# A graph layer on one core: signals by eight batches a block in place of one a tile

### Which function is being tuned?

```python
transformed = jnp.einsum('ni,rio->rno', h, weight)        # 16 relations, 256 x 256 each
msg = transformed[rel_type, src] * norm
out = jax.ops.segment_sum(msg, dst, num_segments=h.shape[0])
x = _layernorm(x + out, axis=-1)
```

### What was edited?

The 35 tiles of a block get eight batches, which end at tiles 4, 9, 13, 17, 22, 26, 30 and 34. TensorE raises its signal at the last tile of a batch, VectorE its own after the last spread of a batch, and the gathers of a batch share one semaphore; the waits stand at the first tile of a batch. The last two tiles, whose gather is optional, keep semaphores of their own. `a_hi` and `a_lo` of a group are written by one instruction each. The spread ring grows from 10 to 15, and one setup step of the first block moves from tile 11 to tile 10.

```diff
-    RING = 10
+    RING = 15
-    BATCH = 5
+    BATCH_ENDS = (4, 9, 13, 17, 22, 26, 30, 34)
+    BATCHES = len(BATCH_ENDS)
...
+        def batch_of(t):
+            return next(i for i, end in enumerate(BATCH_ENDS) if t <= end)
+        def batch_at(t):
+            return next((i for i, end in enumerate(BATCH_ENDS) if t == (BATCH_ENDS[i - 1] + 1 if i else 0)), None)
+        def through(t):
+            return batch_of(t) + 1 if t >= 0 else batch_of(t + CT) + 1 - BATCHES
...
-                                            rows_in[t], 16)
+                                            late_in[OPTIONAL.index(t)] if t in OPTIONAL else batch_in[batch_of(t)], 16)
...
-                    if t % BATCH == 0:
-                        wait(pool, tiles_summed, b, CT, t + BATCH - ROWS)
+                    if batch_at(t) is not None:
+                        wait(pool, tiles_summed, b, BATCHES, batch_at(t) + 1 - BATCHES)
...
-                for h in range(KH):
-                    wait(dve, a_upper_made, b, GROUPS * KH, KH * g + h + 1)
-                    at_g = slice(g * GN, (g + 1) * GN)
-                    dve.tensor_tensor(a_lo[:, b % 2, h, :, at_g],
+                wait(dve, a_upper_made, b, GROUPS, g + 1)
+                at_g = slice(g * GN, (g + 1) * GN)
+                dve.tensor_tensor(a_lo[:, b % 2, :, :, at_g],
...
-                        wait(dve, tiles_summed, b, CT, t + 1 - RING)
+                        if batch_at(t) is not None:
+                            wait(dve, tiles_summed, b, BATCHES, through(BATCH_ENDS[batch_of(t)] - RING))
...
+                        if t in BATCH_ENDS:
+                            ins.then_inc(spreads_made, 1)
...
-                wait(act, tiles_summed, b, CT, group_tiles[g][1] + 1)
+                wait(act, tiles_summed, b, BATCHES, through(group_tiles[g][1]))
...
-                for h in range(KH):
-                    act.activation(a_hi[:, b % 2, h, :, g * GN:(g + 1) * GN],
+                act.activation(a_hi[:, b % 2, :, :, g * GN:(g + 1) * GN],
...
-                        wait(pe, spreads_made, b, CT, t + 1)
-                        if t in OPTIONAL:
+                        i = batch_at(t)
+                        if i is not None:
+                            wait(pe, spreads_made, b, BATCHES, i + 1)
+                            sure = 16 * (min(BATCH_ENDS[i] + 1, OPTIONAL[0]) - t)
+                            wait(pe, batch_in[i], b, sure, sure)
+                        if t == OPTIONAL[0]:
                             wait(pe, optional_rows_in, b, 1, 1)
-                        else:
-                            wait(pe, rows_in[t], b, 16, 16)
...
-                        ins.then_inc(tiles_summed, 1)
+                        if t in BATCH_ENDS:
+                            ins.then_inc(tiles_summed, 1)
```

More of the change, by code:

```diff
@@ L94, in build @@
     PAD_DST = 1 << 19
-    assert NB % 2 == 1 and 2 * CT % RING == 0 and 2 * CT % ROWS == 0
-    assert ROWS >= 2 * BATCH and CT % BATCH == 0 and GROUPS % OPEN == 0
+    assert NB % 2 == 1 and ROWS == CT
+    assert BATCH_ENDS[-1] == CT - 1 and GROUPS % OPEN == 0
     assert SROWS * SROW == E and SP * SC == SROWS and NB <= P and TAIL <= E
@@ L114, in build @@
     AHEAD = (2, 2, 2, 2, 2, 1)
-    SEEK_ROW, SEEK_GATHER, SEEK_EDGE, SEEK_TURN, SEEK_TABLE = 2, 5, 10, 11, 13
+    SEEK_ROW, SEEK_GATHER, SEEK_EDGE, SEEK_TURN, SEEK_TABLE = 2, 5, 10, 10, 13
     WEIGHTS_AT = {2 * n + 1: n for n in range(R)}
@@ L323, in build @@
         a_lower_made = sem("a_lower_made")
-        rows_in = [sem(f"rows_in{t}") for t in range(CT)]
+        batch_in = [sem(f"batch_in{i}") for i in range(BATCHES)]
+        late_in = [sem(f"late_in{t}") for t in OPTIONAL]
         weights_in = [sem(f"weights_in{n}") for n in range(2)]
@@ L447, in gather @@
                                         bass.IndirectOffsetOnAxis(ap=index, axis=0)).then_inc(
-                                            rows_in[t], 16)
+                                            late_in[OPTIONAL.index(t)] if t in OPTIONAL else batch_in[batch_of(t)], 16)
             def confirm():
-                for t, arrived in zip(OPTIONAL, gathered):
-                    pool.wait_ge(rows_in[t], arrived)
+                for s, arrived in zip(late_in, gathered):
+                    pool.wait_ge(s, arrived)
                 pool.sem_inc(optional_rows_in, 1)
@@ L590, in lower_part @@
             def lower_part(b, g):
-                for h in range(KH):
-                    wait(dve, a_upper_made, b, GROUPS * KH, KH * g + h + 1)
-                    at_g = slice(g * GN, (g + 1) * GN)
-                    dve.tensor_tensor(a_lo[:, b % 2, h, :, at_g],
-                                      ps_a[:, g % OPEN, h, :].rearrange("p (n r) -> p r n", r=R),
-                                      a_hi[:, b % 2, h, :, at_g].bitcast(F32), ALU.subtract).then_inc(
-                                          a_lower_made, 1)
+                wait(dve, a_upper_made, b, GROUPS, g + 1)
+                at_g = slice(g * GN, (g + 1) * GN)
+                dve.tensor_tensor(a_lo[:, b % 2, :, :, at_g],
+                                  ps_a[:, g % OPEN, :, :].rearrange("p k (n r) -> p k r n", r=R),
+                                  a_hi[:, b % 2, :, :, at_g].bitcast(F32), ALU.subtract).then_inc(
+                                      a_lower_made, 1)
             def tile_block(b, sums, products, rows_):
@@ L617, in tile_block @@
                         first, end = WIN[t]
-                        wait(dve, tiles_summed, b, CT, t + 1 - RING)
-                        dve.tensor_scalar(spread[:, slot, 0:(end - first) * R], iota[:, 0:(end - first) * R],
-                                          key[:, b % SLOTS, t:t + 1], meta[:, b % SLOTS, 3, t:t + 1],
-                                          ALU.is_equal, ALU.mult).then_inc(spreads_made, 1)
+                        if batch_at(t) is not None:
+                            wait(dve, tiles_summed, b, BATCHES, through(BATCH_ENDS[batch_of(t)] - RING))
+                        ins = dve.tensor_scalar(spread[:, slot, 0:(end - first) * R], iota[:, 0:(end - first) * R],
+                                                key[:, b % SLOTS, t:t + 1], meta[:, b % SLOTS, 3, t:t + 1],
+                                                ALU.is_equal, ALU.mult)
+                        if t in BATCH_ENDS:
+                            ins.then_inc(spreads_made, 1)
                     for g in range(GROUPS):
@@ L680, in copy_edges @@
                 wait(act, edges_turned, b, 1, 1)
-                wait(act, spreads_made, b, CT, -2 * CT)
+                wait(act, spreads_made, b, BATCHES, -2 * BATCHES)
                 act.activation(meta[:, k, :, :], ps_m[:, 0:4 * CT].rearrange("p (a t) -> p a t", a=4),
@@ L686, in evacuate @@
             def evacuate(b, g):
-                wait(act, tiles_summed, b, CT, group_tiles[g][1] + 1)
+                wait(act, tiles_summed, b, BATCHES, through(group_tiles[g][1]))
                 if g == 0:
                     wait(act, products_made, b, 1, -1)
-                for h in range(KH):
-                    act.activation(a_hi[:, b % 2, h, :, g * GN:(g + 1) * GN],
-                                   ps_a[:, g % OPEN, h, :].rearrange("p (n r) -> p r n", r=R),
-                                   ACT.Copy).then_inc(a_upper_made, 1)
+                act.activation(a_hi[:, b % 2, :, :, g * GN:(g + 1) * GN],
+                               ps_a[:, g % OPEN, :, :].rearrange("p k (n r) -> p k r n", r=R),
+                               ACT.Copy).then_inc(a_upper_made, 1)
             def tile_block(b, sums, products, rows_):
@@ L776, in product @@
                         pe.wait_ge(w_lower_made, R)
-                    wait(pe, a_lower_made, b, GROUPS * KH, 0)
+                    wait(pe, a_lower_made, b, GROUPS, 0)
                     wait(pe, residual_added, b, 1, -2)
@@ L800, in tile_block @@
                             seek_turn()
-                        wait(pe, spreads_made, b, CT, t + 1)
-                        if t in OPTIONAL:
+                        i = batch_at(t)
[4 more added lines that the diff above has]
+                        if t == OPTIONAL[0]:
                             wait(pe, optional_rows_in, b, 1, 1)
-                        else:
-                            wait(pe, rows_in[t], b, 16, 16)
                         first, end = WIN[t]
                         groups = [g for g in range(GROUPS) if first < (g + 1) * GN and end > g * GN]
+                        for g in groups:
+                            if group_tiles[g][0] == t:
+                                wait(pe, a_lower_made, b, GROUPS, g - OPEN + 1)
                         for h in range(KH):
-                            for g in groups:
-                                if group_tiles[g][0] == t:
-                                    wait(pe, a_lower_made, b, GROUPS * KH, KH * (g - OPEN) + h + 1)
                             for g in groups:
```

### What does the profiler show before the change?

How to read it: one execution, slowest core, us unless ns; L and a number is a source line. 1 busy time by engine, 2 the same in 40 slices (tenths; PEclk the granted TensorE clock), 3 DMA queues, 4 the chain that set the end, 5 groups by cost and what they waited for, 6 DMA issues and landing times.

```text
span 2528.9 us, 33116 instructions
## 1 busy us (share of the span) xinstructions
PE 2227.5 (88%) x12267; PEld 1946.8 (77%) x12267; DVE 1152.8 (46%) x2871; ACT 270.4 (11%) x559; POOL 1564.7 (62%) x1675
## 2 busy tenths in 40 slices
PE   3598899989989998989888989988999889998988
PEld 3487788878778777877777878777887778787777
DVE  3354444444444454545444454434444544454443
ACT  1110011011101110101011011101111111110010
POOL 5566666666666666666666666666666666666660
PEclk6799999999998999999999999999899999999999
DMA  4333333333333333333333333333333333333331
GB/s 120 110 92 96 93 100 94 96 95 98 95 95 99 94 94 93 97 96 96 93 99 94 98 94 98 92 95 93 98 94 93 98 98 93 94 98 93 97 90 22
DMA packets 107611, 238.86 MB, mean 94 GB/s; under 512 B 31108, under 2 KB 54704, under 8 KB 107454
## 3 DMA queue, kind: packets, MB, share of 16 engines
q0 software_dynamic: 79056, 215.91, 30.2%
q1 hardware_dynamic: 28398, 20.81, 2.9%
HBM read 230.14 MB, written 6.62 MB: 94 GB/s over the span
## 4 chain that ended last, share of the span: by engine, by line
PE 80%; issue 10%; another core or an unknown queue 4%; DVE 4%; ACT 2%; DMA 0%; SPq 0%
PE ps_a L816 57%; PE ps_z L783 15%; PE ps_z L785 7%; DVE a_lo L596 3%; ACT a_hi L695 1%; DVE spread L620 1%; PE ps_m L767 1%; DMA w_raw<-in_L_gnn_weight 0%; PE ps_m L753 0%; SPq L352 0%; DVE w_parts L609 0%; DMA raw<-in_edge_weight 0%; ACT raw_f L675 0%; ACT w_parts L706 0%
## 5 line engine op out<-in xcount | busy, mean ns | idle before, releaser
L446 POOL DMA_INDIRECT rows<-in_x,idx x1642 | 1557.6, 949 | 902.2 <-issue 451.0
L816 PE MATMUL ps_a<-spread,rows 128*128 128x128 f32 (+15 forms) x8820 | 1804.3, 338 | 214.4 <-issue 165.9
L816 PEld LDWEIGHTS ps_a<-spread,rows 128*128 128x128 f32 x8820 | 1386.9, 200 | 393.7 <-issue 221.2
L783 PE MATMUL ps_z<-w_parts,a_hi 128*128 128x512 f32 x1568 | 870.5, 557 | 50.6 <-DVE a_lo L596 28.4
L620 DVE TENSOR_SCALAR spread<-ps_i,key,meta 128x272 f32<-128x272 f32 (+13 forms) x1715 | 753.8, 502 | 95.8 <-remote 55.0
L596 DVE TENSOR_TENSOR a_lo<-ps_a,a_hi 128x512 fp32r<-128x512 f32 x392 | 252.5, 686 | 1176.0 <-ACT a_hi L695 1058.2
L785 PE MATMUL ps_z<-w_parts,a_lo 128*128 128x256 f32 x1568 | 458.0, 292 | 16.9 <-issue 16.7
L695 ACT ACTIVATE a_hi<-ps_a 128x512 fp32r<-128x512 f32 x392 | 212.9, 595 | 1962.5 <-PE ps_a L816 1354.7
L783 PEld LDWEIGHTS ps_z<-w_parts,a_hi 128*128 128x128 f32 x1568 | 317.1, 202 | 92.0 <-DVE a_lo L596 34.1
L785 PEld LDWEIGHTS ps_z<-w_parts,a_lo 128*128 128x128 f32 x1568 | 318.2, 203 | 52.4 <-issue 29.7
L723 ACT ACTIVATE z_std<-z_mv,eps_col 128x1 f32<-128x1 f32 x49 | 14.4, 295 | 236.6 <-issue 157.2
(11 more groups left out here) (53 smaller groups left out, 133.2 us busy)
## 6 DMA issues: line engine op xcount, KB each, us to landing
rows<-in_x,idx POOLq DMA_INDIRECT x1642
xr<-in_x SPq DMA_DIRECT2D x48, 128.0 KB
out<-z_out SPq DMA_DIRECT2D x48, 128.0 KB
w_raw<-in_L_gnn_weight SPq DMA_DIRECT2D x16, 256.0 KB
raw<-in_src SPq DMA_DIRECT2D x48, 17.5 KB
raw<-in_dst SPq DMA_DIRECT2D x48, 17.5 KB
raw<-in_edge_type SPq DMA_DIRECT2D x48, 17.5 KB
raw<-in_edge_weight SPq DMA_DIRECT2D x48, 17.5 KB
```

The source lines that it names most:

```text
L446: pool.indirect_dma_start(rows[:, rows_slot(b, t), :], None, x, bass.IndirectOffsetOnAxis(ap=index, axis=0)).then_inc(rows_in[t], 16)
L783: pe.matmul(zk, a_hi[:, ak, h, r, :], w_parts[:, r, h, :, :].rearrange("p a f -> p (a f)"), start=n == 0, stop=False, skip_group_check=True)
L816: ins = pe.matmul(ps_a[:, g % OPEN, h, (begin - g * GN) * R:(stop - g * GN) * R], rows[:, rows_slot(b, t), h * P:(h + 1) * P], spread[:, s ...
```

### What were the times without the change?

| what | before |
|---|---|
| median of three runs | 2527.52 us |
| profiled execution | 2530.65 us, span 2528.9 us |
| granted TensorE clock, mean | 0.933 |
| TensorE matmul busy | 2227.5 us (88%) |
| VectorE / ScalarE / GpSimd busy | 46% / 11% / 62% |
| chain that ended last | TensorE 80%, issue 10%, VectorE 4%, ScalarE 2% |
| instructions | 33116 |
| one spread, mean | 502 ns, 1715 of them |
| one half of `a_hi`, of `a_lo`, mean | 595 ns, 686 ns, 392 of each |

### What was expected?

TensorE, busy for 88% of the span, was taken to set the time. Winning back 63 us of its idle time, less 10 us for longer evacuation, gave net 53 us, plus a few for spread waits: about 2472 us, from 2385 to 2600.

### What happened to the run time?

New time over old: 1.0114, so slower.

The changed kernel is slower: 2550.41 us in the median of ten runs (2537.71 to 2561.68) against 2522.21 us for the kernel before on the same chip (ten runs, 2516.16 to 2528.76). The ratio is 1.0114, 95% interval 1.009 to 1.0137, so some 28 us. The profiled execution of the changed kernel took 2548.43 us, with a span of 2546.7 us and a mean granted TensorE clock of 0.930 (0.933 before).

The account below looks back on a forecast made before the run.

Parts of the forecast that it names:

- 63 us of backlog removed: TensorE's idle time: a third of 188 us won back by cutting signals and waits, about 63 us.
- 10 us of longer evacuation: Upper then lower part without overlapping halves: 0.4 us more at 26 places where products wait, 10 us.
- If the backlog comes of these, the late signals go too.: TensorE's and VectorE's signals, 35 to 8 a block, waits and halved evacuations: if they cause the backlog, late signals vanish.
- TensorE's unexplained idle time, 188 us: Idle time ending in no release the profile shows: 165.9 us before gather-sum matmuls, 22.1 us before products.
- The five spreads: After the lower part VectorE must finish five spreads, 0.41 us each, before TensorE may take tile 5.
- the sentence on the other side: Late signals stay; five spreads and longer chain cost 1.5 us a block, 73 us, about 2600 us; slower 0.40.

### Why was the prediction wrong?

The prediction was 2472 us, faster, from 63 us of backlog removed and 10 us of longer evacuation. The changed kernel took 1.0114 times the time before (1.009 to 1.0137), 2550 us against 2522: slower, where faster was forecast. **The main cause that is shown is a chain at the seam of two blocks that the change made longer.** ScalarE's upper part, VectorE's lower part and five spreads now stand in a row before TensorE may start tile 5. From the end of a block's last tile to the start of tile 5 of the next it took 6.61 us where it had taken 5.67, 0.94 us more a block, while the rest of a block took 0.50 us less. With half of the gathers left out, so that every signal came on time, the same change made each block 0.98 us longer, 45 us in 46 blocks, and the kernel 57 us (2082 to 2139 us); the seam took 4.37 us in every block where TensorE's own work is 3.41. With all gathers, undoing one link of the chain or both took back 0.0046 to 0.0066 of the 0.0114; the rest can no longer be seen only once TensorE signalled each tile again too (1.0016), and how that part arises is open.

- **The step that failed: "If the backlog comes of these, the late signals go too."** The prediction took TensorE's unexplained idle time, 188 us, for a backlog of signals and put the gain at a third of it, 63 us, a share that no row gave. The late signals do not come of the number of signals. With 8 signals of TensorE a block instead of 35, ScalarE still began 2.27 us after the end of a block's last tile (2.40 before), and over 1 us after the last tile of a group in 115 of 184 cases (96 before). The idle time that nothing explains did fall, by some 88 us, but it came back as waits for VectorE: in 46 blocks TensorE idled 29 us less outside the seam (155.4 to 126.3) and 58 us more in it, from tile 2 to tile 5 (67.6 to 125.2). The kernel before with its 35 signals untouched but half of the gathers left out lost nearly all such delays: one of 184 upper parts came over 1 us late, TensorE idled 2.1 us instead of 223 in 46 blocks, and the time fell from 2498 to 2082 us. The profile held the hint: in the trace of the kernel before, every signal that was due after five gathers in a row or more came over 1 us late (73 of 73), and only 6 of 88 among the first four.

- **The longer evacuation was seen and undercounted.** 0.4 us a time was right (1.92 to 2.28 us), but counted only at the 26 places where TensorE had waited for a lower part. Whether TensorE waits there depends on where its own stalls fall: in the changed kernel it no longer stalled in tiles 2 and 3 (2.31 us from tile 2 to tile 4, now 1.04), so it came to the wait earlier, and the wait for lower parts grew from 28 to 89 us. Putting the halves back alone gave a ratio of 1.0067 (1.0039 to 1.0095), some 12 us back, with intervals that just overlap.

- **The five spreads stood only in the sentence on the other side,** with their right mechanism: VectorE leaves the lower part and must make five spreads before tile 5. That sentence put them and the longer evacuation at 1.5 us a block, some 2600 us in all; its own rows give 1.2 (five spreads of 0.41 us after 1211.76 end 0.8 us after tile 5 had started, and 0.4 us more for the evacuation). With all signals on time they cost 0.95 us, because TensorE's two products fill a part of it (with half of the gathers, lower part to tile 5: 1.46 us in the kernel before, 2.05 in the changed one). That cost needed no late signals; it came in any case and belonged in the sum. The spread signal by tile alone brought the ratio from 1.0114 to 1.0048 (1.0026 to 1.0069).

- **The parts do not add up.** Spread signal and halves together gave 1.0068 (1.0045 to 1.0091), no better than either. With the spread signal by tile the seam's median is already TensorE's own 3.41 us, and what was saved there came back as later signals elsewhere: those of the second group came 5.53 us late in the mean, against 3.36 with the spread signal alone. With TensorE's signal by tile as well, the time can no longer be told from that before, 1.0016 (0.998 to 1.0052). So part of the loss seems to go with the batched tile signal, though these two intervals just overlap; by which way is open.

- **What stays open** is why the gathers hold back TensorE's signals: the length of a run, the traffic (96 to 66 GB/s) and the 16 counts that each gather adds to a semaphore all changed together when half of the gathers went. The Trainium skill, on its page "Perfetto Trace Analysis", section "Tensor Engine Instruction (MATMUL, LD_WEIGHTS)", has the signal pushed when PSUM has acknowledged the writes, and then propagated to all engines. With half of the gathers the trace fits that as a short step, 0.04 us from the modelled end of the last matmul to the next engine's start; no step there accounts for the 3 to 7 us seen with all of them. As the ends of matmuls are modelled, the traces do not tell a late last write from a signal that was late after it.

### What carries over to other kernels?

Before signals are batched, find what the late ones have in common: here it was the gathers of GpSimd, and not the number of signals. A batched signal makes the first consumer wait for the last producer, so it should be charged at the place where the producer has just come out of a longer wait, here behind the evacuation at the block's seam. A label such as "issue" can hide a wait: compare the start with the ends of what the engine needs before it is counted as a stall. When an engine stalls for a reason that stays, time saved in one place can be given back in another, as it was here, and parts must be tried together as well as alone.

### What did the runs show of the hardware?

- ScalarE starts 0.04 us after the modelled end of the last matmul in the first four gathers of a run (median; over 1 us in 9 of 127 cases) and over 1 us late, in every one of 177 cases of the two traces, from the sixth gather on. In the changed kernel TensorE's semaphore itself goes up that late, 0.02 us before ScalarE starts, in all 115 late cases.
- While signals are held back, TensorE goes on for some time and then stalls itself, also in the middle of a tile where it has nothing to wait for: a gap of 1.36 us stands before the third-last matmul of a tile in the changed kernel, at 1203.57.
- With the stalls the clock is lower as well. Over 400 us in mid-kernel the granted clock was 0.95 with TensorE busy for 358 us, a mean of stretches at 2.4 GHz and, for 38 us, at 1.2 GHz; it was 1.00, which is 2.4 GHz throughout, with half of the gathers and 399 us busy. No single gap of TensorE from 200 to 2400 us of the first trace was longer than 2.5 us. The Trainium skill's page "TensorE: Matmul & The Clock Gate", section "HAM oscillation — how this bites in real kernels", has the clock fall after idle gaps of TensorE; the two traces agree in that the lower level is gone from this stretch together with the gaps.
